# An audio tower of 32 clips: every turn of tokens to features by DMA, and new orders on all engines

**Trace summary.** How to read it: one execution, slowest core, us unless ns; L and a number is a source line. 1 busy time by engine, 2 the same in 40 slices (tenths; PEclk the granted TensorE clock), 3 DMA queues, 4 the chain that set the end, 5 groups by cost and what they waited for, 6 DMA issues and landing times. The chain is left out here.

```text
span 812.1 us, 19035 instructions
## 1 busy us (share of the span) xinstructions
PE 749.6 (92%) x6292; PEld 666.6 (82%) x6292; DVE 692.0 (85%) x2719; ACT 548.7 (68%) x1340; POOL 316.1 (39%) x664
## 2 busy tenths in 40 slices
PE   4888899999999999999999999999999999998865
PEld 2676798888888888888888988888888888887753
DVE  3588999999999999989999999999999999998541
ACT  4446577777677776776777777776777777756653
POOL 3124344434333444334334444343344443432311
PEclk9789999999999999999999999999999999999996
DMA  6000011011110010011100110111100101000000
GB/s 168 6 0 16 17 25 25 17 25 25 26 25 19 18 26 20 21 27 25 25 21 16 25 25 17 26 26 25 24 17 20 27 16 25 21 20 21 20 14 15
DMA packets 46038, 19.98 MB, mean 25 GB/s; under 512 B 35890, under 2 KB 45482, under 8 KB 45940
## 3 DMA queue, kind: packets, MB, share of 16 engines
q1 hardware_dynamic: 45940, 18.77, 9.7%
HBM read 6.32 MB, written 6.14 MB: 15 GB/s over the span
## 5 line engine op out<-in xcount | busy, mean ns | idle before, releaser
L766 PE MATMUL bank_x<-expert_h,y_s 128*125 128x384 f16 x1024 | 212.4, 329 | 5.2 <-DVE h L1100 5.2
L424 POOL TENSOR_SCALAR var_eps<-moments 125x2 f32<-125x2 f32 x128 | 30.3, 237 | 376.9 <-issue 307.1
L766 PEld LDWEIGHTS bank_x<-expert_h,y_s 128*125 128x125 f16 x1024 | 132.6, 137 | 31.6 <-DVE h L1100 11.4
L1095 DVE SCALAR_TENSOR_TENSOR h<-bank_x,mix_w,h 125x192 f32<-125x192 f32 x256 | 94.0, 407 | 3.2 <-PE bank_x L766 1.5
L428 POOL TENSOR_TENSOR rdev<-var_eps,minus_half 125x2 f32<-125x2 f32 x128 | 91.8, 717 | 10.8 <-POOL var_eps L424 0.2
L1100 DVE SCALAR_TENSOR_TENSOR h<-bank_x,mix_w,h 125x192 f32<-125x192 f32 x256 | 93.8, 408 | 0.0
L1069 DVE BATCH_NORM_STATS2 stats<-h 125x6 f32<-125x192 f32 x256 | 79.4, 352 | 6.4 <-ACT h L637 2.1
L766 PE MATMUL bank_x<-expert_h,y_g 97*125 97x384 f16 x256 | 84.5, 330 | 0.0
L773 PE MATMUL bank_c<-y_s,w_h 128*128 128x250 f16 x512 | 75.8, 278 | 3.2 <-ACT units_h L672 2.1
L773 PEld LDWEIGHTS bank_c<-y_s,w_h 128*128 128x128 f16 x512 | 50.9, 104 | 12.7 <-ACT units_h L672 3.1
L1082 DVE TENSOR_SCALAR y<-h,moments,rdev 125x192 f32<-125x192 f32 x128 | 50.6, 436 | 5.1 <-POOL rdev L428 4.1
(11 more groups left out here) (218 smaller groups left out, 2235.5 us busy)
## 6 DMA issues: line engine op xcount, KB each, us to landing
out<-out_sb SPq DMA_DIRECT2D x32, 187.5 KB
frame_sb<-in_x SPq DMA_DIRECT2D x32, 97.7 KB
xn_t<-xn_tok SPq DMA_TRANSPOSE x64, 2.4
expert_f<-in_expert_w SPq DMA_DIRECT2D x1, 768.0 KB
expert_f<-in_expert_w SPq DMA_DIRECT2D x1, 576.0 KB
w_sb<-in_w SPq DMA_DIRECT2D x1, 384.0 KB
w_f<-in_w SPq DMA_DIRECT2D x1, 256.0 KB
wv_f<-in_wv SPq DMA_DIRECT2D x1, 192.0 KB, 7.5
```

Of the source, the lines that this page charges most:

```text
L766: last = pe.matmul(out_ap, a_, w_, start=(n == 0), stop=(n == len(five) - 1))
L1095: dve.scalar_tensor_tensor(h2[xp][:, t, :], bank_x[t][0:T, 0:C], mix_w[xp][:, t, 2 * pair:2 * pair + 1], so_far[:, t, :], ALU.mult, ALU.ad ...
```

**Timings so far.**

| | before |
|---|---|
| median of 3 runs | 814.71 us |
| the profiled execution | 813.94 us |
| its span | 812.1 us |
| PE busy | 749.6 us (92%) |
| PEld (weight loads) busy | 666.6 us (82%) |
| DVE busy | 692.0 us (85%) |
| ACT busy | 548.7 us (68%) |
| POOL busy | 316.1 us (39%) |
| DMA queue of the core | 9.7% of 16 engines |
| granted TensorE clock, mean | 0.978 |

**Reference program.**

```python
h = tok(x)                                  # per clip: 250 frames of 100 samples, hop 160; window, DFT power,
                                            # mel filters, log(. + 1e-6), DCT, projection to C = 192
h = h + attn0(layernorm(h))                 # 64 query tokens attend to the 186 others, then a projection
h = h + moe(layernorm(h), router, experts)  # softmax router, top 2 of 8 experts of 192x192, normalised weights
h = h + attn1(layernorm(h), Wk, Wq, Wv)     # normalised again over the whole clip; softmax(q k^T) v
h = h + switch(layernorm(h))                # best of 8 experts: exact gelu(x w1 + b1) w2 + b2, times its probability
# x is (32, 40000) f32, the output (32, 250, 192) f32; layernorm eps is 1e-5
```

**Modification.**

- y1 and y3 are no longer turned on TensorE. ScalarE writes the high f16 part and VectorE the low one into a token-major tile of 512 columns a half (high parts, low parts, tails, and a plane with the rows of ones for the bias), and one transposing DMA a half turns it. xn keeps three planes of 128 columns, laid out in the same way.
- The router's 8 columns follow the last pair of experts in the weights, that pair runs first (`ORDER`), and its matmuls have 392 columns. VectorE reads the scores from the experts' banks.
- The one-hot of the switch is f16 and is turned by a matmul with an f16 identity. The statistic of the clip is summed over both halves by POOL, so that one matmul takes it instead of two.
- Frames of clip j + 1 are loaded in step j; frame loads and output stores are split at 112 of 125 partitions.
- TensorE's first work of a step is now what the step before did last: the turn of the one-hot, the turn of the probabilities, hidden units, experts 2 and 3, hidden units, second mix, experts 4 to 7; then the output, experts 0 and 1 of the next clip, the second attention's scores, the switch, values and the first attention's projection. Parts of VectorE's, ScalarE's, POOL's and SyncE's programs move to the following step as well, and VectorE's chains of small dependent operations (router weights, best expert) are interleaved with each other and with the statistics. Each chain has its own semaphore in place of `ve_own` and `po_own`.

```diff
+LOW, TAIL, HIGH = 0, C, 2 * KA
+PLANE = HIGH + KA
+TOK = 4 * KA
+EVEN = T // 16 * 16
+
+STAGES = {"F": -1, "A": 0, "L": 0, "B": 1, "C": 2, "X": 2, "N": 3, "D": 4, "E": 5, "O": 6}
...
+            def to_features(tok, feat, landed):
+
+                for t in range(2):
+                    sp.dma_start_transpose(feat[:, t, :, :], tok[:, t, 0:feat.shape[2] * KA]).then_inc(landed, 16)
+
+            def load_frames(f):
+
+                for p in (slice(0, EVEN), slice(EVEN, T)):
+                    sp.dma_start(frame_sb[f % 2][p, :, :], frames[f][p, :, 0:FRAME]).then_inc(s_frames[f % 2], 16)
+
...
+                if n_late is not None:
+
+                    sp.wait_ge(ac_xn, n_late + 1)
+                    sp.wait_ge(ve_xn, n_late + 1)
+                    if old(n_late, 2):
+
+                        sp.wait_ge(pe_values, n_late - 1)
+                    to_features(xn_tok, xn_t[n_late % 2], s_xn[n_late % 2])
+                if f is not None:
+                    if old(f, 2):
+
+                        sp.wait_ge(pe_frames, f - 1)
+                    load_frames(f)
+                if b_late is not None:
+
+                    sp.wait_ge(ac_y1, b_late + 1)
+                    sp.wait_ge(ve_y1s, b_late + 1)
+                    if old(b_late, 2):
+
+                        sp.wait_ge(pe_expert, 8 * (b_late - 1))
+                    to_features(y1_tok, y1_t[b_late % 2], s_y1[b_late % 2])
                 if e is not None:
 
+                    sp.wait_ge(ac_y3, e + 1)
+                    sp.wait_ge(ve_y3s, e + 1)
+                    if old(e, 2):
+
+                        sp.wait_ge(pe_hidden, 2 * e - 2)
+                        sp.wait_ge(ac_mask, e - 1)
+                    to_features(y3_tok, y3_t[e % 2], s_y3[e % 2])
...
+            def high_tokens(y, tok, landed, b):
+
+                if old(b, 1):
+
+                    act.wait_ge(landed[(b - 1) % 2], 32 * ((b - 1) // 2 + 1))
+                act.activation(tok[0:T, :, HIGH:HIGH + C], y[:, :, :], ACT.Copy)
+                return act.activation(tok[0:T, :, TAIL:HIGH], y[:, :, KA:C], ACT.Copy)
+
...
-            def passes(act_s, act_g, parts, cols, toks):
-                if act_g is None:
-
-                    low, mixed, high = (act_s[:, toks, n, 0:T] for n in range(3))
+            def passes(feat, parts, cols, toks):
+                low, mixed, high = (feat[:, toks, n, 0:T] for n in range(3))
+                if parts in (wv_h, qk_h):
+
                     last_act, kg = mixed, slice(0, 128)
                 else:
-                    high, mixed, low = (act_s[:, n, toks] for n in range(3))
                     kg = slice(0, KM if parts is w1_h else KG)
-                    last_act = act_g[kg, toks]
...
-                token_major(bank_x[g % 2][0:T, 0:PAIR], y1_s[xp], y1_g[xp], expert_h,
-                            slice(pair * PAIR, (pair + 1) * PAIR), half(t)).then_inc(pe_expert, 1)
+                at = ORDER[pair] * PAIR
+                cols = slice(at, at + PAIR + (EXPERTS if pair == 0 else 0))
+                token_major(bank_x[g % 2][0:T, 0:cols.stop - cols.start], y1_t[x_ % 2], expert_h,
+                            cols, t).then_inc(pe_expert, 1)
...
+                if e_late is not None:
+
+                    pe.wait_ge(ve_hot, e_late + 1)
+                    for t in range(2):
+                        last = pe.matmul(bank_e[0:KM, t * T:(t + 1) * T], hot[:, t, :], ident_h[0:T, 0:T],
+                                         start=True, stop=True)
+                    last.then_inc(pe_hot_t, 1)
...
+                    pe.wait_ge(po_y2_var, n_late + 1)
+                    if old(n_late, 1):
+                        pe.wait_ge(ve_h3, n_late)
+                    pe.matmul(bank_d2[:, 0:1], token_mean[:, :], y2_sum[:, :],
+                              start=True, stop=True).then_inc(pe_clip, 1)
...
+                    pe.wait_ge(s_y1[x_ % 2], 32 * (x_ // 2 + 1))
                     experts(x_, xp, 0)
                     experts(x_, xp, 1)
...
-                    pe.wait_ge(ve_y3s, e + 1)
-                    for t in range(2):
-                        last = token_major(bank_e[0:T, t * EXPERTS:(t + 1) * EXPERTS], y3_s, y3_g,
-                                           switch_h, slice(0, EXPERTS), half(t))
+                    pe.wait_ge(s_y3[e % 2], 32 * (e // 2 + 1))
+                    if old(e, 1):
+                        pe.wait_ge(ve_out, e)
+                    for t in range(2):
+                        last = token_major(bank_e[0:T, t * EXPERTS:(t + 1) * EXPERTS], y3_t[e % 2],
+                                           switch_h, slice(0, EXPERTS), t)
                     last.then_inc(pe_switch, 1)
...
-            def low_parts(bank, parts):
-
-                dve.tensor_tensor(parts[:, 2, :], bank[:, 0:TOKENS], parts[:, 0, :], ALU.subtract)
-                return dve.tensor_tensor(parts[0:KB, 1, :], bank[KB:128, TOKENS:2 * TOKENS],
-                                         parts[KB:128, 1, :], ALU.subtract)
+            def low_tokens(y, tok):
+
+                return dve.tensor_tensor(tok[0:T, :, LOW:C], y[:, :, :], tok[0:T, :, HIGH:HIGH + C], ALU.subtract)
...
+                        dve.wait_ge(pe_expert, 8 * c + t + 1)
+                        settled(dve)
+                        dve.max(top[:, t, :], bank_x[t][0:T, PAIR:PAIR + EXPERTS]).then_inc(ve_top_found, 1)
```

More of the change, by code:

```diff
@@ L164, in tower @@
         y1 = sb("y1", [T, 2, C])
-        y1_s = [sb(f"y1_s{i}", [128, 3, TOKENS], F16) for i in range(2)]
-        y1_g = [sb(f"y1_g{i}", [128, TOKENS], F16) for i in range(2)]
+        y1_tok = sb("y1_tok", [128, 2, TOK], F16)
+        y1_t = [sb(f"y1_t{i}", [128, 2, 4, 128], F16) for i in range(2)]
         top = sb("top", [T, 2, 8])
@@ L205, in tower @@
         y3 = sb("y3", [T, 2, C])
-        y3_s = sb("y3_s", [128, 3, TOKENS], F16)
-        y3_g = sb("y3_g", [128, TOKENS], F16)
+        y3_tok = sb("y3_tok", [128, 2, TOK], F16)
+        y3_t = [sb(f"y3_t{i}", [128, 2, 4, 128], F16) for i in range(2)]
         best = sb("best", [T, 2, 8])
@@ L214, in tower @@
         route_prob = sb("route_prob", [T, 2])
-        hot = sb("hot", [T, 2, KM])
+        hot = sb("hot", [T, 2, KM], F16)
+        ident_h = sb("ident_h", [128, 128], F16)
         hot_t = sb("hot_t", [KM, TOKENS], F16)
@@ L247, in tower @@
         s_embed = sem("s_embed")
+        s_y1 = [sem(f"s_y1{i}") for i in range(2)]
+        s_y3 = [sem(f"s_y3{i}") for i in range(2)]
         s_xn = [sem(f"s_xn{i}") for i in range(2)]
@@ L303, in settled, with shifted @@
             eng.nop(nofuse=True)
[L305 to L309, removed]
         def old(b, back):
             return not isinstance(b, int) or b >= back
+        def shifted(j, stage, by):
+            b = j - STAGES[stage] - by
+            return (b if 0 <= b < CLIPS else None), b % 2
         def first(j, n):
@@ L391, in _ @@
+                if o is not None:
+                    sp.wait_ge(ve_out, o + 1)
+                    for p in (slice(0, EVEN), slice(EVEN, T)):
+                        sp.dma_start(out_tokens[o][p, :, :], out_sb[o % 2][p, :, :]).then_inc(s_stored[o % 2], 16)
             run(sp, step)
             for i in range(2):
-                sp.wait_ge(s_stored[i], 16 * (CLIPS // 2))
+                sp.wait_ge(s_stored[i], 32 * (CLIPS // 2))
         @block.gpsimd
@@ L414, in _ @@
             pool.memset(xn_tok[:, :, :], 0.0)
-            for g in (y1_g[0], y1_g[1], y3_g):
-                pool.memset(g[:, :], 0.0)
+            for g in (y1_tok, y3_tok):
+                pool.memset(g[:, :, :], 0.0)
             pool.memset(neg_top[:, :], 0.0).then_inc(s_ones, 1)
@@ new lines, in step @@
+                if d_late is not None:
+                    layernorm(3, d_late)
+                    power_minus_half(3, d_late)
+                if n_late is not None:
+                    pool.wait_ge(ve_clip_var, n_late + 1)
+                    if old(n_late, 1):
+                        pool.wait_ge(ve_values, n_late)
+                    pool.tensor_tensor(clip_rdev[:, :], clip_var_eps[:, :], minus_half[:, 0:1],
+                                       ALU.pow).then_inc(po_clip_pow, 1)
+                    pool.wait_ge(po_clip_pow, n_late + 1)
+                    settled(pool)
+                    pool.tensor_scalar(clip_rdev_v[:, :], clip_rdev[:, :], 1.0 / VALUE_SCALE, None,
+                                       ALU.mult).then_inc(po_clip_rdev, 1)
@@ new lines, in step @@
+                if x_late is not None:
+                    if old(x_late, 1):
+                        pool.wait_ge(ac_y2, x_late)
+                    one_pass_layernorm(2, x_late)
+                    if old(x_late, 1):
+                        pool.wait_ge(pe_clip, x_late)
+                    pool.tensor_tensor(y2_var[:, :], moments[2][:, :, 1], rdev[2][:, :],
+                                       ALU.mult).then_inc(po_scaled_var, 1)
+                    pool.wait_ge(po_scaled_var, 2 * x_late + 1)
```

(160 more changed lines are left out.)

572 lines of the change are left out of this document (213 added, 359 removed).

**Outcome.** The edit saved 4.5% of the run time.

| | before | after |
|---|---|---|
| median | 814.63 us (4 runs, 813.44 to 814.8) | 776.66 us (4 runs, 773.88 to 781.99) |
| ratio, 95% interval | | 0.9545, 0.9493 to 0.9597 |
| the profiled execution | 813.94 us | 781.99 us |
| its span | 812.1 us | 780.2 us |

The kernel became 38 us faster. The profiled execution of after is the slowest of its four, so its rows explain 31.9 us and not all of the 38.

What follows compares the result with a forecast made beforehand. TensorE was taken to bound the kernel before, VectorE to decide after the change. A step of 23.0 us was to become 21.3, 1.7 less; over 32 steps 53 us, 814.7 to 762 us, 8 in 10 between 742 and 792.

Steps and rivals of the forecast that it cites:

- TensorE bounds the kernel, and the turns and the router are what it loses: Steady step: TensorE, busy 194.5 of 200 us, loses turns of y3 (0.46 us), y1 (the same) and separate router (0.55 us).
- The 0.60 us wait for the one-hot goes, so that TensorE loses 2.4 us of a step: TensorE's steady step: one-hot turn moves to the next step, its wait goes; 2.4 of 23.0 us leave, about 20.6 needed.
- VectorE then decides, at 21.3 us: Steady step: VectorE needs 20.6 us of work, two nearly full engines never mesh perfectly; step 21.3 us, 1.7 us less.
- Little is gained or lost in filling and draining: Start and end of the kernel: little gained there, with the step's saving counted over 32 steps as 53 us.
- The rival: two turns of y3 stand bare in every step, 890 us: Before the switch matmul: two 2.4 us landings add 4.8 us to TensorE's 20.6, 25.4 us a step; slower given 0.09.
- The sum: Whole kernel: 1.7 us less a step over 32 steps, 53 us, from 814.7 to about 762 us.

**Why the prediction was right, and where it was off.**

The main cause of the outcome: TensorE does nearly all of its step without a pause, and the change takes 1.77 us of matmuls from each step: the turns of y1 and y3 (0.88 us), the router's own group (0.55 us) and cheaper forms of the one-hot turn and the clip statistic. (A turn is the transposition of a clip's token rows to feature rows.) An undisturbed step, one in which nothing comes late, fell from 22.98 to 21.15 us. With 1.38 us of matmuls put back a step (the router apart, y0 turned three times) and all else as changed, the kernel took 812.05 us, against 814.6 before and 776.7 after. So with the matmuls back, the new order, the hidden waits and VectorE's lighter work together keep next to nothing of the gain. The pace is not TensorE's alone, though: a step is a loop over TensorE and VectorE, in which 0.42 us of extra VectorE work cost 0.34 us a step just ahead of the combination of the third pair of experts (782.4 us) and 0.18 us just behind it (778.1 us).

- *TensorE bounds the kernel, and the turns and the router are what it loses.* Right in the main. The two turns and the router were put at 1.47 us and measured 1.43, less 0.03 for the router's columns in the other matmuls; one-hot turn and clip statistic were put at 0.3 and measured 0.37.
- *The 0.60 us wait for the one-hot goes, so that TensorE loses 2.4 us of a step.* This step failed in part. Most of the wait went, but others of the same sum came: 0.35 us around the last pair of experts, behind a stall of VectorE beside POOL (with POOL's subtraction held back until y1 is normalised, it went, and the kernel took 763.9 us), 0.19 before the hidden units, 0.17 left before the one-hot, and small ones. TensorE's part of the gain was 1.83 us and not 2.4.
- *VectorE then decides, at 21.3 us.* The step came out at 21.15 us undisturbed and 21.47 on average, near 21.3, but not for that reason, so the nearness is in part luck. VectorE's busy time was put at 20.6 us and measured 20.04, with an avoidable stall of 0.8 us in it. It was neither engine alone: an extra 0.42 us on VectorE cost 0.18 or 0.34 us a step by its place. On TensorE the router's group, 0.52 us by its starts, cost 0.90 us a step when it was put back alone (799.1 us), with some 0.35 us of it a longer wait for VectorE's one-hot, and y0's two extra turns, 0.86 us, cost 0.43.
- *Little is gained or lost in filling and draining.* This was the largest miss. In the profiled execution the fill was 5.0 us shorter and the drain 11.0 us longer. The traces show two likely causes that no run separated: outputs come 10.7 us later in their step, and y3's turn keeps TensorE waiting for 1.5, 3.2 and 6.0 us in the last three steps, about 3 us more than the kernel before waited there; a lower granted clock in the drain (0.87 against 0.91) goes with it. A saving of 1.7 us for all 32 steps was therefore too much; 24 full steps gave 37.9 us.
- *The rival: two turns of y3 stand bare in every step, 890 us.* It holds in the drain only. In the steady steps TensorE waited for y3 alone in two of 24, for 0.3 and 0.4 us.
- The sum: 53 us were forecast, 38 us measured, so 776.7 us instead of 762, inside 742 to 792 us. (32 steps of 1.7 us would be 54.4 us.) In the profiled execution, which gained 31.9 us, the 24 full steps fell short of 1.7 us each by only 2.9 us, though y1's turn or VectorE came late in eight of them and put 0.32 us a step on the undisturbed 21.15. Nearly all of the gap is in the fill and the drain: the 13.6 us put down for the other eight steps did not come, and the two together lost 6.0 us.

**What to carry over.**

When a pipeline in fixed program order has one nearly full engine, count the matmuls that leave it and expect one wait removed to come back as others; check by putting the same time back as dummy work in the new order, and put a dose in more than one place before an engine is called free. Count full steps apart from fill and drain: a stage moved later in its step can lengthen the last clip's way out, and a chain through DMA that hides in the steady state stands bare at the end. And look for one engine's instruction that takes three times its usual length at a fixed place; delaying the neighbour that runs beside it gave more here (12.7 us) than one could read from either engine's busy time.

**What the runs showed of the hardware.**

POOL can hold VectorE up for the length of a whole POOL instruction. In 19 of the 24 full steps of the changed kernel VectorE's combination of 125x2 elements and POOL's addition for h1 started within 0.02 us of each other. In 16 of them the combination took 0.15 us; in the other three it took 0.93 to 0.96 us, and these are the three steps that came late for VectorE. One step of each kind:

```profile
597.62 0.15 DVE L1249 SCALAR_TENSOR_TENSOR denom<-exp_sum,top_exp 125x2 f32<-125x2 f32 x1
```

```profile
618.77 0.96 DVE L1249 SCALAR_TENSOR_TENSOR denom<-exp_sum,top_exp 125x2 f32<-125x2 f32 x1
```

```profile
597.62 0.96 POOL L552 TENSOR_TENSOR h<-h,y 125x384 f32<-125x384 f32 x1
...
618.77 0.95 POOL L552 TENSOR_TENSOR h<-h,y 125x384 f32<-125x384 f32 x1
```

One took 0.15 us and the other 0.96 us, as long as POOL's; the second step was 0.8 us longer. The Trainium skill (SBUF — State Buffer, Who interferes with whom) says that VectorE and GpSimd share one pair of ports as an exclusive lock, that a VectorE instruction with two inputs in SBUF contends with a GpSimd one that reads SBUF, and that in VectorE's two-port modes the first one to issue holds the pair for its whole instruction. By that rule the trace agrees: the stalled instruction has two inputs in SBUF, POOL's reads SBUF, and the stalled one lasts as long as POOL's. That the first normalising instruction ran in 0.52 us inside POOL's first subtraction (456.20 to 457.34) fits it less well; starts on POOL are rough.

SyncE spends mostly 1.18 to 1.28 us on issuing each turn of 384 or 512 columns, so the four turns of y1 and y3 take it about 5 us a step. Issuing them from two engines at once is ruled out by the Trainium skill (DMA: Bandwidth & Descriptors, Silent corruption: two transposing streams in flight at once): the later stream's first transpose must wait until the earlier stream has completed. No run here shows it.
